# Two graph layers with layer norms on 8 cores: inputs packed into one DRAM array, loads on one queue in order of use, matmul fillers, eps inside the statistics, and a new instruction order

**Profiler page.** The page is one execution under the profiler, slowest core; times in us unless marked ns, Lnnn a source line. Parts: engine busy times, 40 slices in busy tenths (PEclk is TensorE's granted clock), DMA queues, the critical chain, the costliest instruction groups (busy, mean ns, idle before and its releaser), DMA issues.

```text
span 87.6 us, 2074 instructions; the slowest of 8 cores (84.1 to 87.6 us)
## 1 busy us (share of the span) xinstructions
PE 72.4 (83%) x685; PEld 63.9 (73%) x685; DVE 64.7 (74%) x268; ACT 50.4 (58%) x191; POOL 50.1 (57%) x92
## 2 busy tenths in 40 slices
PE   4389439999999999999999699999999999990000
PEld 1065228989999999899899689988999988770000
DVE  1010361409376899899799999998999999999960
ACT  0500103303622524599899898989999999850220
POOL 0000670480127833159409935799999689888870
PEclk9999965579999999999999999999999999999955
DMA  0888997950000000000000000000000000131113
GB/s 0 244 219 218 301 326 197 216 218 7 0 7 0 0 0 0 0 11 4 0 0 0 0 7 0 0 7 7 0 0 4 7 0 0 65 117 58 60 60 119
DMA packets 3758, 5.44 MB, mean 62 GB/s; under 512 B 418, under 2 KB 2340, under 8 KB 3748
## 3 DMA queue, kind: packets, MB, share of 16 engines
q1 hardware_dynamic: 3316, 4.79, 18.7%
q10 hardware_dynamic: 432, 0.52, 2.0%
HBM read 4.26 MB, written 1.05 MB: 61 GB/s over the span
## 4 chain that ended last, share of the span: by engine, by line
PE 46%; DVE 20%; POOL 16%; DMA 9%; issue 4%; SPq 1%; POOLq 1%; DVEq 0%
PE bank L723 23%; PE bank L713 9%; POOL rstd L343 9%; DMA xT_sb<-xT 9%; DVE bank L632 5%; PE bank L823 4%; PE bank L882 3%; DVE act L599 3%; POOL var_eps L340 3%; PE bank L874 3%; PE bank L833 2%; DVE xT_lo L490 2%; POOL offset L364 2%; DVE nmax L632 2%; DVE oT_lo L490 1%
## 5 line engine op out<-in xcount | busy, mean ns | idle before, releaser
L452 ACT ACTIVATE prob<-bank,nmax 128x128 f32<-128x128 f32 x64 | 23.1, 419 | 0.0
L376 POOL TENSOR_TENSOR prob<-prob,rinv 128x512 f32<-128x512 f32 x15 | 15.5, 1048 | 4.1 <-DVE rinv L638 4.1
L632 DVE CUSTOM_DVE_ANT_0 bank<-bank,mask_sb 128x128 f32<-128x128 f32 x64 | 16.3, 319 | 0.0
L452 ACT ACTIVATION_READ_ACCUMULATOR prob<-bank,nmax 128x1 f32 x64 | 16.3, 258 | 0.0
L343 POOL TENSOR_TENSOR rstd<-var_eps,mhalf_c 128x1 f32<-128x1 f32 (+1 forms) x20 | 12.3, 614 | 1.6
L632 DVE DVE_READ_ACCUMULATOR2_ANT nmax<- 128x1 f32 x64 | 8.9, 140 | 0.0
L882 PE MATMUL bank<-ident,prob 128*128 128x128 f32 x64 | 8.9, 277 | 0.0
L340 POOL TENSOR_TENSOR var_eps<-mean_var,eps_c 128x1 f32<-128x1 f32 (+1 forms) x20 | 4.0, 200 | 8.3 <-DVE mean_var L574 8.3
L882 PEld LDWEIGHTS bank<-ident,prob 128*128 128x128 f32 x64 | 7.0, 140 | 0.9 <-issue 0.4
L459 ACT COPY prob<-bank 128x512 f32<-128x512 f32 x12 | 7.1, 666 | 0.3 <-PE bank L882 0.3
L723 PE MATMUL bank<-x1T_hi,wqk_hi 128*128 128x256 f32 x32 | 6.9, 297 | 0.0
(11 more groups left out here) (112 smaller groups left out, 208.1 us busy)
## 6 DMA issues: line engine op xcount, KB each, us to landing
act<-x SPq DMA_DIRECT2D x4, 256.0 KB, 11.1
out<-act SPq DMA_DIRECT2D x8, 128.0 KB, 1.7
xT_sb<-xT SPq DMA_DIRECT2D x3, 256.0 KB, 7.8
wqkv_sb<-w_qkv SPq DMA_DIRECT2D x1, 768.0 KB, 10.3
wv0T_sb<-wv0T ACTq DMA_DIRECT2D x2, 128.0 KB, 4.4
xT_sb<-xT SPq DMA_DIRECT2D x2, 128.0 KB, 3.9
wq_sb<-wq SPq DMA_DIRECT2D x1, 256.0 KB, 5.1
wk_sb<-wk ACTq DMA_DIRECT2D x1, 256.0 KB, 7.0
```

The lines of the kernel that those rows point to most:

```text
L376: nc.gpsimd.tensor_tensor(prob[p][:, r], prob[p][:, r], rinv[p][:, r].unsqueeze(2).to_broadcast([N, J, N]), ALU.mult).then_inc(prob_by_poo ...
L452: last = nc.scalar.activation(prob[p][:, r, j], bank[score_bank[p][r]][:, j * N:(j + 1) * N], ACT.Exp, bias=nmax[p][:, r, j:j + 1], scale= ...
L632: last = nc.vector.tensor_tensor_reduce(out=score, in0=score, in1=mask_sb[:], scale=1.0, scalar=LARGEST, op0=ALU.add, op1=ALU.min, accum_o ...
```

**Old kernel.**

| what | value |
|---|---|
| median of 3 runs | 89.22 us |
| the profiled execution | 89.38 us |
| its span on the slowest core (core 1) | 87.6 us |
| spans of the 8 cores | 84.1 to 87.6 us |
| their granted TensorE clocks | 0.921 to 0.961 |
| busy: PE, VectorE (DVE), ScalarE (ACT), GpSimd (POOL) | 72.4, 64.7, 50.4, 50.1 us |
| bytes read by the core | 4.26 MB |

**Computes.**

```python
def L0(x, adj, Wq, Wk, Wv):            # x: 64 graphs of 128 nodes, 256 features
    q, k, v = x @ Wq.T, x @ Wk.T, x @ Wv.T
    rel = adj.T * (q @ k^T)
    rel = rel / norm(rel, axis=2, keepdims=True)
    return rel @ v

def L1(x, w_qkv, w_proj, b_proj, gamma, beta, mask):   # 8 heads of 32
    q, k, v = split(x @ w_qkv)
    a = softmax(where(mask == 0, -inf, q k^T / sqrt(32)))
    o = (a @ v) @ w_proj + b_proj
    return o + layernorm(o) * gamma + beta

x = layernorm(x + L0(x, adj, ...))     # eps 1e-5
x = layernorm(x + L1(x, ..., adj))
```

**Modification.** All inputs are concatenated on the host in one DRAM array, a section for each load. All loads are issued by SyncE; the two chunks that hold wq0 and wk0 side by side come first, then x^T of pair 0, wv0T, x^T of pair 1 and the rest. TensorE's first work is M, accumulated chunk by chunk, after 7 warm-up matmuls (4 before) and followed by 2 fillers. The statistics tiles get a third, constant group of three numbers (0, 0, eps times 256), so that the aggregated variance holds eps already; GpSimd's addition of eps goes, and its negated mean is folded into the product for the offset. The rounding of M moves from GpSimd to VectorE, copies of v0, u, keys, queries and transposed probabilities move between ScalarE and VectorE, and the last normalisation of probabilities that VectorE did goes to GpSimd. The order of the steps on every engine and the assignment of the banks are new. Of the diff, the core:

```diff
-    WARM_UP = 4
+    WARM_UP = 7
+    FILL = 2
     LAST = PAIRS - 1
...
-        eps_c = sb("eps_c", [128, S])
         mhalf_c = sb("mhalf_c", [128, S])
...
-        stats = [sb_pairs(f"stats{i}", [N, S, 6]) for i in range(3)]
+        stats_sb = sb("stats_sb", [N, 3, PAIRS, S, 9])
+        stats = [[stats_sb[:, i, p] for p in range(PAIRS)] for i in range(3)]
         mean_var = [sb_pairs(f"mean_var{i}", [N, S, 2]) for i in range(3)]
-        var_eps = [sb_pairs(f"var_eps{i}", [N, S]) for i in range(3)]
         rstd = [sb_pairs(f"rstd{i}", [N, S]) for i in range(3)]
-        negated_mean = sb_pairs("negated_mean", [N, S])
         offset = sb_pairs("offset", [N, S])
...
+        def section(name):
+            start, rows, width = sections[name]
+            return packed[start:start + rows * width].rearrange("(p w) -> p w", p=rows)
...
-            def on_rows(v, rows):
-                return v.rearrange("(a n) -> a n", a=1).to_broadcast([rows, D])
+            def load(tile, name, loaded):
+                sp.dma_start(flat_rows(tile), section(name)).then_inc(loaded, DMA)
 
             def load_x(p):
-                sp.dma_start(act[p][:], x[p]).then_inc(x_loaded[p], DMA)
+                load(act[p][:], f"x{p}", x_loaded[p])
 
             def load_xT(p):
-                sp.dma_start(xT_sb[p][:], xT[p]).then_inc(xT_loaded[p], DMA)
-
+                load(xT_sb[p][:], f"xT{p}", xT_loaded[p])
 
             for c in range(C):
-                sp.dma_start(xT_sb[0][:, c], xT[0][:, c]).then_inc(xT0_loaded[c], DMA)
-            sp.dma_start(wq0_sb[:], wq0).then_inc(wqk0_loaded, DMA)
+                load(w0_sb[:, c], f"w0_{c}", wqk0_loaded[c])
+            for c in range(C):
+                load(xT_sb[0][:, c], f"xT0_{c}", xT0_loaded[c])
+            for c in range(C):
+                load(wv0T_sb[:, c], f"wv0T_{c}", wv0T_loaded[c])
             load_xT(1)
+            load(adj_sb[:], "adj", adj_loaded)
             load_xT(2)
-            sp.dma_start(adj_sb[:], adj).then_inc(adj_loaded, DMA)
             load_x(0)
-            sp.dma_start(wqkv_sb[:], w_qkv).then_inc(wqkv_loaded, DMA)
+            load(wqkv_sb[:], "w_qkv", wqkv_loaded)
             load_xT(3)
             load_x(1)
-            sp.dma_start(gamma_bc[:], on_rows(gamma, 128)).then_inc(vectors_loaded, DMA)
-            sp.dma_start(beta_bc[:], on_rows(beta, 128)).then_inc(vectors_loaded, DMA)
+            load(vectors[:], "vectors", vectors_loaded)
             load_x(2)
-            sp.dma_start(wproj_sb[:], w_proj).then_inc(wproj_loaded, DMA)
-            sp.dma_start(bias_rows[:], on_rows(b_proj, 2)).then_inc(bias_loaded, DMA)
+            load(wproj_sb[:], "w_proj", wproj_loaded)
+            load(bias_rows[:], "bias", bias_loaded)
             load_x(3)
...
-                nc.gpsimd.memset(eps_c[:], EPS).then_inc(pool_consts, 1)
+                third = stats_sb[:, :, :, :, 6:9].rearrange("n a b c k -> n (a b c) k")
+                nc.gpsimd.memset(third[:, :, 0:2], 0.0).then_inc(pool_consts, 1)
+                nc.gpsimd.memset(third[:, :, 2:3], EPS * D).then_inc(pool_consts, 1)
...
-            def split_m_hi():
-                for a in range(C):
-                    pool.wait_ge(m_taken[a], 1)
-                rounded(m_hi[:], m_sb[:]).then_inc(m_hi_done, 1)
...
-                sums.append((i, p))
-                nc.gpsimd.tensor_tensor(var_eps[i][p][:, graphs], mean_var[i][p][:, graphs, 1], eps_c[:, graphs],
-                                        ALU.add).then_inc(var_eps_done, 1)
-                pool.wait_ge(var_eps_done, len(sums))
-                nc.gpsimd.tensor_tensor(rstd[i][p][:, graphs], var_eps[i][p][:, graphs], mhalf_c[:, graphs],
+                nc.gpsimd.tensor_tensor(rstd[i][p][:, graphs], mean_var[i][p][:, graphs, 1], mhalf_c[:, graphs],
                                         ALU.pow).then_inc(rstd_done_, 1)
...
-                scaled(negated_mean[p][:, s:s + 1], mean_var[2][p][:, s, 0:1], -1.0).then_inc(offset_parts_done, 1)
                 inverse_deviation(2, p, slice(s, s + 1), offset_parts_done)
                 offsets.append((p, s))
-                pool.wait_ge(offset_parts_done, 2 * len(offsets))
-                nc.gpsimd.tensor_tensor(offset[p][:, s:s + 1], negated_mean[p][:, s:s + 1], rstd[2][p][:, s:s + 1],
-                                        ALU.mult).then_inc(rstd_done[2][s], 1)
+                pool.wait_ge(offset_parts_done, len(offsets))
+                nc.gpsimd.tensor_scalar(offset[p][:, s:s + 1], mean_var[2][p][:, s, 0:1], rstd[2][p][:, s:s + 1], -1.0,
+                                        ALU.mult, ALU.mult).then_inc(rstd_done[2][s], 1)
...
-            split_xT_hi(1); split_wv0_lo(); constants(); split_m_hi(); split_xT_lo(2); split_xT_lo(3)
-            relation_norm(0); x1_deviation(0); relation_norm(1); add_beta(0); relation_norm(2); x1_deviation(1)
-            x1_deviation(2); relation_norm(3); add_beta(1); split_wv1_lo(); add_beta(2); x1_deviation(3)
-            normalise(0, 0); normalise(0, 3); normalise(0, 1); normalise(0, 2); normalise(1, 2); normalise(1, 0)
-            normalise(1, 3); normalise(2, 0); normalise(1, 1); split_wp_lo(); normalise(2, 3); add_beta(3)
-            normalise(2, 1); normalise(2, 2); o_deviation(0, 0); normalise(3, 3); o_deviation(0, 1); normalise(3, 1)
-            normalise(3, 2); o_deviation(1, 0); y1_deviation(0, 1); o_deviation(1, 1); y1_deviation(0, 0)
-            y1_deviation(1, 0); y1_deviation(1, 1); o_deviation(2, 0); o_deviation(2, 1); o_deviation(3, 1)
-            y1_deviation(2, 0); o_deviation(3, 0); y1_deviation(2, 1); y1_deviation(3, 1); y1_deviation(3, 0)
+            constants(); split_xT_lo(1); split_xT_hi(2); split_wv0_lo(); relation_norm(0); x1_deviation(0)
+            split_xT_hi(3); relation_norm(1); split_xT_lo(3); relation_norm(2); x1_deviation(1); x1_deviation(2)
+            split_wv1_lo(); add_beta(0); add_beta(1); split_wp_lo(); relation_norm(3); normalise(0, 3); add_beta(2)
+            normalise(0, 1); x1_deviation(3); normalise(0, 2); normalise(0, 0); normalise(1, 0); normalise(1, 1)
+            normalise(1, 3); normalise(2, 1); normalise(1, 2); normalise(2, 0); normalise(2, 2); normalise(2, 3)
+            o_deviation(0, 0); o_deviation(0, 1); add_beta(3); normalise(3, 2); normalise(3, 1); y1_deviation(0, 0)
+            o_deviation(1, 0); o_deviation(1, 1); normalise(3, 0); normalise(3, 3); y1_deviation(1, 0)
+            y1_deviation(0, 1); o_deviation(2, 0); o_deviation(2, 1); y1_deviation(1, 1); y1_deviation(2, 0)
+            o_deviation(3, 0); y1_deviation(2, 1); o_deviation(3, 1); y1_deviation(3, 0); y1_deviation(3, 1)
...
-            def load_weights():
-                for c in range(C):
-                    scalar.dma_start(wv0T_sb[:, c], wv0T[:, c]).then_inc(wv0T_loaded[c], DMA)
-                scalar.dma_start(wk0_sb[:], wk0).then_inc(wqk0_loaded, DMA)
-
-            def split_xT_hi(p):
-                scalar.wait_ge(xT_loaded[p], DMA)
-                nc.scalar.copy(xT_hi[p][:], xT_sb[p][:]).then_inc(xT_hi_done[p], 1)
...
-            load_weights()
-            take_m(0); split_wqk_hi(); split_xT_hi(3); take_u(1); split_wv1_hi(); take_v0(1); sum_squares(0)
-            take_u(2); sum_squares(1); sum_squares(2); split_x1T_hi(0); take_u(3); take_keys(0); take_queries(0)
-            split_wp_hi(); split_x1T_hi(1); sum_squares(3); split_x1T_hi(2); exps(0, 1); take_v0(3); exps(0, 2)
-            take_keys(1); exps(0, 0); exps(0, 3); take_keys(2); exps(1, 1); exps(1, 2); take_queries(2)
-            split_x1T_hi(3); exps(1, 3); exps(1, 0); take_pT(0, 3); exps(2, 0); take_queries(3); exps(2, 3)
-            take_keys(3); take_pT(1, 2); split_oT_hi(0); exps(2, 1); exps(2, 2); take_pT(1, 1); take_pT(1, 0)
-            exps(3, 3); take_pT(2, 3); split_oT_hi(1); exps(3, 1); exps(3, 2); take_pT(2, 0); take_values(2)
-            take_pT(2, 1); take_pT(2, 2); exps(3, 0); split_oT_hi(2); take_values(3); take_pT(3, 3); take_pT(3, 2)
-            take_pT(3, 1); take_pT(3, 0); make_x2(0, 1); make_x2(0, 0); take_last_oT(1); make_x2(1, 0)
-            take_last_oT(0); make_x2(1, 1); make_x2(2, 0); make_x2(2, 1)
+            take_m(1); take_u(0); take_v0(0); take_u(1); sum_squares(0); take_u(2); take_v0(1); split_wqk_hi()
+            sum_squares(1); split_wp_hi(); take_v0(2); sum_squares(2); split_x1T_hi(0); take_queries(0); take_u(3)
...
+            def split_m_hi():
+                for a in range(C):
+                    dve.wait_ge(m_taken[a], 1)
+                nc.vector.tensor_copy(m_hi[:], m_sb[:]).then_inc(m_hi_done, 1)
...
-                nc.vector.bn_stats(stats[i][p][:, s], y).then_inc(stats_done[i][s], 1)
+                nc.vector.bn_stats(stats[i][p][:, s, 0:6], y).then_inc(stats_done[i][s], 1)
...
-            def normalise(p, r):
-                dve.wait_ge(rinv_done[r], p + 1)
```

(172 more changed lines are left out.)

142 lines of the change are left out of this document (54 added, 88 removed).

**Estimate beforehand.** The prediction took TensorE, with VectorE close behind, to bound the middle, so only the two ends could pay: 89.2 - 4.5 (start) - 1.7 (end) = 83.0 us, range 80.5 to 86.5 us.

**Effect.** Run time went down by 8.0%.

The kernel took 82.1 us, the median of 4 runs (82.0 to 82.24), against 89.16 us for the kernel before in the same comparison: a ratio of 0.9204 with a 95% interval of 0.9163 to 0.9245, 7.1 us less. The spans of the 8 cores are 79.7 to 80.2 us, where they were 84.1 to 87.6 us; the slowest gained 7.4 us and the best one 4.4 us. The same kernel was run again in a later comparison, beside the last experiments, and gave another number there; it is told with them.

What follows compares the result with a forecast made beforehand.

Steps and rivals of the forecast that it cites:

- The start: Kernel start: with 512 KB first, M's halves run by about 5 us; TensorE's work some 6 us earlier, 4.5 us counted.
- VectorE's relief: VectorE, close behind TensorE: relieved by about 2 us and starting earlier, but unable to follow the earlier start fully.
- The idle gap and the clock: Between M's halves: TensorE idles 2.63 us waiting for a bank, then the granted clock falls to 0.62 from 14 to 20 us.
- The tail: After TensorE's last projection: GpSimd's queue loses 4 to 5 us, a chain of about 7 us remains; 1.5 to 2 us gained.
- The sum: Whole kernel: 89.2 us less 4.5 at the start and 1.7 at the end gives 83.0 us.
- The way in which it could have ended on the other side: Start: one queue dribbles, clock at half longer, waits on VectorE mid-kernel; start gives nothing, 90.5 us; chance of slower 0.03.

**Why the prediction was right.**

- The main cause. M (the product of wq0 and wk0, which the relations need) was made late and in two pieces, and TensorE's idle gap between them cost it its clock. With M's weights first, a bank without a wait, a longer warm-up and fillers, TensorE makes M in one go at 4.14 us, its granted clock stays at 1.00 where it had been 0.62 from 14 to 20 us, and it stops 5.3 us earlier (73.5 against 78.8 us), of 7.4 us that the span fell. Each piece was shown by itself: with the weights issued behind the other early loads again the kernel took 86.67 instead of 82.1 us; with 4 warm-up matmuls instead of 7 and no fillers 84.19 us (0.9774 and 0.9487 of the kernel before beside them, where the whole change had 0.9204); and the kernel before with nothing but M's second half in a bank of its own took 86.84 us instead of 89.3 us (ratio 0.9768), and no core fell to 0.50 of the clock behind M. With that bank and eps inside the statistics, and nothing else, the kernel before took 84.95 us against 89.55 us. The rest of the gain belongs to the order of the loads, the longer warm-up and the new order of the steps together; the packed array, the single queue and the work moved between ScalarE, VectorE and GpSimd were not tried by themselves.
- The start was forecast at about 6 us ahead, 4.5 us of it kept, as VectorE would not follow fully. Measured are 6.3 us ahead after the relations of pair 2, and 5.3 us at the last matmul. The step was right in kind, and 1.0 us was taken back, not 1.5. It was not lost by VectorE's lagging all along, as forecast: from 20 to 66 us TensorE never idles, and the loss lies in two gaps of 0.77 and 0.79 us near its end, ended by copies of ScalarE's (the kernel before has one gap of 0.69 us, in the middle). VectorE is busy 13.92 of the 14 us around them and may stand behind these copies; that wasn't separated. VectorE's relief was forecast at about 2 us; its busy time fell from 64.7 to 63.6 us.
- The idle gap and the clock were named together. They can be told apart in part: with only ten matmuls on zeros put into the gap of the kernel before, three cores ran them at full rate, kept the clock and came to 83.7 to 84.2 us of span, about what the one core of before that kept its clock (84.1 us, granted 1.00 from 12 to 16 us, where the slowest had 0.50) had by itself. The same matmuls from M's second half to the relations took 5.6 us there and 8.4 us on the slowest core of before. So some 3 us of the slowest core's gain is clock. The kernel's time didn't move by these fillers (88.91 against 89.29 us): on three cores M came too late for them, and two were granted 0.82 for 16 us. The time is that of the slowest of eight cores, and the change makes all eight alike: 79.7 to 80.2 us, after 84.1 to 87.6 us.
- The Trainium skill, TensorE: Matmul & The Clock Gate, Part 1, says that "the default state is throttled, and activity releases the throttle". The traces agree: the first four warm-up matmuls, 512 columns each, take 1.89 us (about 0.42 us from one to the next, 1.2 GHz), and ten of the same put behind M's first half take 2.32 us (about 0.22 us apart, 2.4 GHz).
- The tail was forecast at 1.5 to 2 us, from GpSimd's queue losing 4 to 5 us and a remaining chain of about 7 us. Measured are 2.1 us and 6.7 us. The reason given was only half: in the tail the relief of GpSimd is worth little without the new order, and the new order nothing without the relief. Behind the last matmul stand 8.8 us before, 8.3 us with eps inside in the old order (GpSimd then waits eight times, 3.2 us, for VectorE's means), up to 9.1 us with eps apart in the new order, and 6.7 us with both. In the old order the relief took 1.5 us off the kernel (87.7 us), but 1.0 us of it ahead of the last matmul, where TensorE no longer waits 0.69 us for a normalisation.
- The sum, 83.0 us, was 0.9 us too high: the start gave 0.8 and the tail 0.4 us more than forecast, on the span, which fell 7.4 us where the time fell 7.1. The way in which it could have ended on the other side was a dribbling queue, a clock at half and waits on VectorE. Half rate did come back with M's weights issued late and with the short warm-up, but neither run was slower than the kernel before. What did bring the kernel there was not in the forecast. In a later comparison the same kernel did come out at 89.06 us, 0.9944 of the kernel before beside it, but there TensorE was busy throughout and half of the cores or more had a mean granted clock of 0.82 to 0.84, in the kept trace 0.81 from about 13 us to the end. With that level the gain is nearly gone, and neither the forecast nor its range speaks of it.

**What to carry to other kernels.**

Look at the first idle gap of TensorE, and at what it does to the rate of the matmuls behind it: here a bank wait of 2.6 us cost about as much again in clock. Load first what the longest chain starts with, and give its result a bank that waits for nobody. When an engine at the end looks full, ask who feeds it: taking work out of its queue and handing it its inputs earlier shortened the tail only together. Measure a denser kernel on more than one chip, and more than once, before its gain is believed.

**What the runs showed of the hardware that was not expected.**

- A granted clock of 0.81, for whole pairs of cores, from 11 to 13 us until TensorE's work ends: 0.81 in all windows from 16 to 78 us on core 5 of the repeated kernel, 7 us of its span (86.5 against 79.2 to 79.7 us). Means of 0.81 to 0.84 came in 14 of 14 runs of the new order on two chips (three kernels: unchanged, eps apart, and only its addition), and in none of the 12 other runs of the new order (unchanged, with the short warm-up and no fillers, M's weights behind), where the lowest mean is 0.92. No core of the kernel before had a mean under 0.916. Short stretches are not rare: in the kept traces cores 4 and 5 of the kernel before have 0.81 from 22 to 25 us, with M's second half in a bank of its own four cores have it from 18 to 20 us, with M's weights behind two cores from 18 to 20 us, and with the gap filled in the old order two cores for 16 us. In another run of that last kernel four cores had means of 0.83 to 0.86, and it took 94.38 us. Ahead of the long stretch, from 10 to 12 us, the clock was 1.00 while the loads moved over 300 GB/s; whether that matters wasn't tried.
- The Trainium skill, TensorE: Matmul & The Clock Gate, Part 1, describes a peak-current limiter that takes a die to 13/16 of 2.4 GHz (1.95 GHz, 0.8125) once three of its cores run dense matmuls, and holds it while the load lasts. The level agrees with the rows (0.81), and in some runs it was on all four cores of a die. That the whole die always goes there does not agree: with eps apart, cores 0 and 1 had 0.815 and 0.814 and cores 2 and 3 of the same die 0.947 and 0.960. And the kernel before, with TensorE busy on all cores too, had no core with a mean under 0.916 on the same chip.
- The granted clock can stand at 1.00 in stretches where matmuls run at half rate. With 4 warm-up matmuls and no fillers it is 1.00 from 8 to 12 us, and the eight matmuls of u take 3.75 us instead of 1.97. In the first 14 us the durations are the better witness.
- Two small instructions on GpSimd's queue of nearly the same length (203 and 190 ns) had very different prices: with the additions alone put back, the cores at full clock had 83.0 to 84.0 us of span (all but one of them), where the unchanged kernel had 78.8 to 79.9 us on the same chip; with the negations besides, on another chip, they had no more (82.6 to 83.8 us), and GpSimd waited 0.7 us for VectorE's means instead of 1.8 us.
